# Quantised cross attention and a routed feed-forward layer on one core: column sums as one row, biases by single-word transfers, constant products on TensorE, a new order in the front

**Trace summary.** How to read it: one execution, slowest core, us unless ns; L and a number is a source line. 1 busy time by engine, 2 the same in 40 slices (tenths; PEclk the granted TensorE clock), 3 DMA queues, 4 the chain that set the end, 5 groups by cost and what they waited for, 6 DMA issues and landing times.

```text
span 321.0 us, 4577 instructions
## 1 busy us (share of the span) xinstructions
PE 301.7 (94%) x1804; PEld 149.1 (46%) x1804; DVE 197.0 (61%) x339; ACT 113.5 (35%) x128; POOL 13.9 (4%) x27
## 2 busy tenths in 40 slices
PE   0489999999999999999999999999999999999993
PEld 0234499644544446444444444444444444444441
DVE  4887999969498843765672444648645407135543
ACT  2787598589444495111016300146010000111000
POOL 2100120100002300000000000000000000000000
PEclk9999999999999999999999999999999999999999
DMA  7999708447801560001910006600000000000355
GB/s 257 414 325 344 246 3 244 152 108 198 284 2 21 112 131 2 2 0 37 382 43 0 0 2 202 256 2 0 0 0 0 2 0 3 1 0 2 132 204 195
DMA packets 34311, 34.55 MB, mean 108 GB/s; under 512 B 14789, under 2 KB 29165, under 8 KB 34285
## 3 DMA queue, kind: packets, MB, share of 16 engines
q1 hardware_dynamic: 34276, 34.20, 33.6%
q10 hardware_dynamic: 8, 0.00, 0.0%
HBM read 26.86 MB, written 4.19 MB: 97 GB/s over the span
## 4 chain that ended last, share of the span: by engine, by line
PE 85%; DVE 10%; POOL 1%; DMA 1%; issue 1%; ACT 1%; DVEq 0%
PE PS L1376 26%; PE PS L1197 19%; PE PS L1397 13%; PE PS L1238 13%; PE PS L1132 6%; DVE stats L683 3%; PE PS L1224 2%; PE PS L1210 2%; DVE X L754 2%; PE PS L1139 1%; POOL lnR L394 1%; DMA X<-in_x_dram 1%; DVE wrow L763 1%; PE PS L1245 1%; PE PS L1149 1%
## 5 line engine op out<-in xcount | busy, mean ns | idle before, releaser
L1197 PE MATMUL PS<-areaT,areaW 128*128 128x512 f16 x288 | 62.5, 379 | 0.0
L1197 PEld LDWEIGHTS PS<-areaT,areaW 128*128 128x128 f16 x288 | 28.1, 98 | 33.6
L1238 PE MATMUL PS<-SW,areaH 128*128 128x512 f16 x192 | 41.8, 379 | 0.0
L1397 PE MATMUL PS<-areaW,areaH 128*128 128x512 f16 x192 | 41.8, 379 | 0.0
L1376 PE MATMUL PS<-areaT,area 128*128 128x512 f16 x192 | 41.6, 379 | 0.0
L1376 PE MATMUL PS<-areaT,areaW 128*128 128x512 f16 x192 | 41.6, 379 | 0.0
L627 ACT ACTIVATE SA<-PS,ecol 128x512 f32<-128x512 f32 x8 | 5.5, 687 | 93.0 <-PE PS L1376 93.0
L1132 PE MATMUL PS<-area,areaQ 128*128 128x512 f16 x128 | 32.9, 409 | 3.1 <-DVE area L720 2.2
L1070 DVE SCALAR_TENSOR_TENSOR X<-PS,gcol,X 128x1024 f32<-128x1024 f32 (+1 forms) x18 | 21.0, 1164 | 15.8 <-PE PS L1397 15.8
L1376 PEld LDWEIGHTS PS<-areaT,area 128*128 128x128 f16 x192 | 18.8, 98 | 22.6
L1376 PEld LDWEIGHTS PS<-areaT,areaW 128*128 128x128 f16 x192 | 18.8, 98 | 22.7
(11 more groups left out here) (159 smaller groups left out, 289.2 us busy)
## 6 DMA issues: line engine op xcount, KB each, us to landing
areaT<-in_ctx_dram SPq DMA_DIRECT2D x12, 512.0 KB, 7.4
ring<-in_L_ffn_sw_dram SPq DMA_DIRECT2D x12, 512.0 KB, 6.0
X<-in_x_dram SPq DMA_DIRECT2D x8, 512.0 KB, 7.1
ring<-in_L_ffn_ew_dram SPq DMA_DIRECT2D x4, 1024.0 KB, 7.0
out_dram<-X SPq DMA_DIRECT2D x7, 512.0 KB, 2.6
ring<-in_ctx_dram SPq DMA_DIRECT2D x4, 512.0 KB, 4.1
wrow<-in_L_ffn_ew_dram SPq DMA_DIRECT2D x2, 1024.0 KB, 9.1
rows<-in_L_ffn_eb_dram SPq DMA_DIRECT2D x2, 512.0 KB, 9.0
```

The costliest lines, as they stand in the source:

```text
L1197: last = mm(PS[:, SU_BANK[half * SC + c] + w, lo:hi], SW[:, wp, 2 * c + w, k, :], XT[:, xp, k, tk], start=(k == 0 and n == 0), stop=(k == ...
L1238: last = mm(PS[:, pb + h, :], HT[:, hp, c, i * P:(i + 1) * P], SW3[:, wp, c, hs], start=(c == 0 and n == 0), stop=(c == SC - 1 and n == 2))
L1397: last = mm(PS[:, 2 * (i % 2) + h, :], HE[:, hp, c, i * P:(i + 1) * P], W3S[j][:, wp, c, hs], start=(c == 0 and n == 0), stop=(c == HC - 1 ...
```

**Timings so far.**

- time, median of 3 runs: 322.33 us (322.28 to 322.64)
- profiled execution: its own time: 322.68 us
- its span in the trace: 321.0 us
- TensorE busy: 301.7 us (94%)
- VectorE busy: 197.0 us (61%)
- ScalarE busy: 113.5 us (35%)
- mean granted TensorE clock: 0.998
- DMA packets, of these under 512 B: 34311, 14789

**Reference program.**

```python
def fake_quant(x, s, z):
    return (clip(round(x / s + z), 0, 255) - z) * s

# block 1: a product of two quantised operands, one batch after the other
x = x + tanh(g_xattn) * matmul(fake_quant(layernorm(x)), fake_quant(ctx_4096))   # ctx: (2, 1024, 1024)

# block 2: routed experts (2 of 16 for each token, by groups) and a shared expert
xt = layernorm(x).reshape(-1, 1024)
gate = top2_in_best_2_of_4_groups(softmax(xt @ router_w + router_b) + router_bias)
y = sum(gate[:, e] * ((silu(xt @ ew1[e] + eb1[e]) * (xt @ ew2[e] + eb2[e])) @ ew3[e] + eb3[e]) for e in range(16))
z = (silu(xt @ sw1 + sb1) * (xt @ sw2 + sb2)) @ sw3 + sb3        # inner width 512
x = x + tanh(g_ffn) * (y + z)
```

**Modification.**

1. Batch 1's column sums no longer enter by four products for each tile. Two products with a matrix of ones make one row (`column_row`, after the fifth tile's products), ScalarE scales it into RC, and VectorE adds RC to each of the four tiles (`add_columns`). Batch 0 keeps its column sums.
2. Batch 1's row sums are reductions on VectorE (`token_sum`) in place of 32 TensorE products.
3. The shared and the expert biases are written straight into their place along the partitions by transfers of single 4-byte words (1,024 and 8,192 words); TensorE's turns and VectorE's copies of them go. The expert ones are issued behind the last turned tokens, and VectorE scales them after it has listed the experts.
4. TensorE gets 114 products of two constant matrices (128x128, result unused) at six places of the front.
5. The order of the front changes on three engines: context row block 3 is quantised ahead of x tile 2, its clamp and its sum are apart, the fourth tile's turned rows are taken from the accumulator before context row block 5, tile 2's products go later.
6. The low halves of two of the shared down weights are made ahead of batch 1's last sums and the gate of the fourth up block, and ScalarE makes three high halves ahead of that block's silu.

```diff
--- before
+++ after
...
...
@@ -271,12 +272,11 @@
 
             for r in range(4):
                 load_chunk(r)
-            sp.dma_start(sbr[0:SC, :], sb1.rearrange("(c p) -> c p", p=P)).then_inc(sbr_in, 16)
-            sp.dma_start(sbr[SC:2 * SC, :], sb2.rearrange("(c p) -> c p", p=P)).then_inc(sbr_in, 16)
+            with nc.allow_non_contiguous_dma(reason="bias vectors laid along the partitions"):
+                for w, sbw in enumerate((sb1, sb2)):
+                    sp.dma_start(sbT[:, w, :], sbw.rearrange("(c p) -> p c", p=P)).then_inc(sb_in, 16)
             for i in range(TB, NT):
                 sp.dma_start(X[:, i, :], x_t[i]).then_inc(x_in[i], 16)
-            sp.dma_start(ebr[:, 0:INTER], eb1[:, :]).then_inc(eb_in, 16)
-            sp.dma_start(ebr[:, INTER:SI], eb2[:, :]).then_inc(eb_in, 16)
             sp.dma_start(rb[:, 0, :], router_b.partition_broadcast(P)).then_inc(bias_in, 16)
             sp.dma_start(rb[:, 1, :], router_bias.partition_broadcast(P)).then_inc(bias_in, 16)
             sp.dma_start(RW32[:, :, :], router_w.rearrange("(k p) e -> p k e", p=P)).then_inc(bias_in, 16)
@@ -311,9 +311,14 @@
                 load_chunk(r)
             for j in range(2):
                 sp.wait_ge(q1t_in[j], 32)
+            sp.wait_ge(rs_rdy, TB)
             sp.dma_start(SB3, sb3.partition_broadcast(P)).then_inc(sb3_in, 16)
             for i in range(TB, NT):
                 turn_tokens(i)
+            with nc.allow_non_contiguous_dma(reason="bias vectors laid along the partitions"):
+                for w, ebw in enumerate((eb1, eb2)):
+                    for c in range(HC):
+                        sp.dma_start(EBT[:, HC * w + c, :], ebw[:, c * P:(c + 1) * P].rearrange("e p -> p e")).then_inc(eb_in, 16)
 
 
             def load_up(a):
@@ -488,7 +493,7 @@
             def su_silu_of(u):
                 act.wait_ge(su_done, u + 1)
                 if u == 0:
-                    act.wait_ge(sbT_rdy, 2)
+                    act.wait_ge(sbT_rdy, 1)
                 if u >= 2:
                     act.wait_ge(su_lo, u - 1)
                 nc.scalar.activation(SA[:, u % 2, :], PS[:, SU_BANK[u], :], ACT.Silu,
@@ -511,11 +516,11 @@
             quant_x(1)
             quant_ctx(0, 2)
             evac_q1(1)
+            quant_ctx(0, 3)
             quant_x(2)
-            quant_ctx(0, 3)
             quant_ctx(0, 4)
+            evac_q1(2)
             quant_x(3)
-            evac_q1(2)
             quant_ctx(0, 5)
             gate_tanh()
             quant_ctx(0, 6)
@@ -553,12 +558,15 @@
             su_hi_of(2)
             quant_ctx(1, 6)
             quant_ctx(1, 7)
-            su_silu_of(3)
             hi_chunk("sw3", 0)
             hi_chunk("sw3", 1)
+            hi_chunk("sw3", 2)
+            su_silu_of(3)
             su_hi_of(3)
-            hi_chunk("sw3", 2)
             hi_chunk("sw3", 3)
+            act.wait_ge(cs_done, 1)
+            nc.scalar.activation(RC.rearrange("p (h n) -> p h n", h=2), PS[:, AT_BANK[NT - 1]:AT_BANK[NT - 1] + 2, :],
+                                 ACT.Identity, scale=cf[:, 5:6]).then_inc(rc_rdy, 1)
             for i in range(TB, NT):
                 ln_half(i)
                 ln_rows(i)
@@ -638,7 +646,7 @@
 
             act.wait_ge(gte_rdy, 1)
             act.wait_ge(el_rdy, 1)
-            act.wait_ge(ebt_rdy, 2)
+            act.wait_ge(ebt_rdy, 1)
             prepare(0, 0)
             n = expert_count(act)
 
@@ -712,6 +720,16 @@
                 dve.wait_ge(q1_T, i + 1)
                 v.tensor_copy(Q1T[:, i, :, :], bank16(2 + i % 2)).then_inc(q1_rdy, 1)
 
+            def clamp_only(k):
+
+                dve.wait_ge(c_int, k + 1)
+                v.tensor_scalar(Q2[:, k, :], QI[:, k % 2, :], QMAX, -HALF, ALU.min, ALU.add).then_inc(q2_rdy, 1)
+
+            def add_s2(k):
+
+                dve.wait_ge(q2_rdy, k + 1)
+                link(v.tensor_tensor(S2[:, :], S2[:, :], Q2[:, k, :], ALU.add))
+
             def clamp_ctx(b, k):
 
                 dve.wait_ge(c_int, b * KC + k + 1)
@@ -737,15 +755,21 @@
                 v.scalar_tensor_tensor(lo, ring[:, r % 4, :], WS, hi, ALU.mult, ALU.subtract).then_inc(sw_lo, 1)
 
             def row_terms(b):
-                dve.wait_ge(r1_done, b + 1)
-                v.tensor_scalar(r1[:, b * TB:(b + 1) * TB], PS[:, 3, 0:TB], cf[:, 7:8], cf[:, 6:7], ALU.mult, ALU.add)\
+                if b == 0:
+                    dve.wait_ge(r1_done, 1)
+                else:
+                    dve.wait_ge(rs_rdy, TB)
+                v.tensor_scalar(r1[:, b * TB:(b + 1) * TB], rs[:, :] if b else PS[:, 3, 0:TB], cf[:, 7:8], cf[:, 6:7], ALU.mult, ALU.add)\
                     .then_inc(r1_rdy, 1)
 
             def shared_biases():
 
-                dve.wait_ge(sb_T, 1)
-                v.tensor_copy(sbT[:, 0, :], PS[:, 3, 8:8 + SC]).then_inc(sbT_rdy, 1)
-                v.tensor_scalar(sbT[:, 1, :], PS[:, 3, 8 + SC:8 + 2 * SC], UPS, None, ALU.mult).then_inc(sbT_rdy, 1)
+                dve.wait_ge(sb_in, 32)
+                v.tensor_scalar(sbT[:, 1, :], sbT[:, 1, :], UPS, None, ALU.mult).then_inc(sbT_rdy, 1)
+
+            def token_sum(i):
+
+                v.tensor_reduce(rs[:, i - TB:i - TB + 1], QB[:, i % 2, :], AX, ALU.add).then_inc(rs_rdy, 1)
 
             def attend(i):
 
@@ -787,10 +811,8 @@
 
             def expert_biases():
 
-                dve.wait_ge(eb_T, 1)
-                pe_b = PS[:, 3, 64:64 + 2 * HC * E].rearrange("p (c e) -> p c e", c=2 * HC)
-                v.tensor_copy(EBT[:, 0:HC, :], pe_b[:, 0:HC, :]).then_inc(ebt_rdy, 1)
-                v.tensor_scalar(EBT[:, HC:, :], pe_b[:, HC:, :], UPS, None, ALU.mult).then_inc(ebt_rdy, 1)
+                dve.wait_ge(eb_in, 16 * 2 * HC)
+                v.tensor_scalar(EBT[:, HC:, :], EBT[:, HC:, :], UPS, None, ALU.mult).then_inc(ebt_rdy, 1)
 
             def small_work():
                 dve.wait_ge(rw_hi, 1)
@@ -908,18 +930,20 @@
             dve.wait_ge(x_in[3], 16)
             bn(3)
             clamp_x(2)
+            clamp_only(3)
             coefs(3, 1, cf[:, 3:4], None, sc6[:, 1:2])
-            clamp_ctx(0, 3)
+            add_s2(3)
             clamp_ctx(0, 4)
             clamp_x(3)
+            evac_q1(3)
             clamp_ctx(0, 5)
-            evac_q1(3)
             clamp_ctx(0, 6)
             clamp_ctx(0, 7)
             link(v.tensor_scalar(cf[:, 9:10], sc6[:, 3:4], -1.0, HALF, ALU.mult, ALU.add))
             dve.wait_ge(tanh_rdy, 2)
             link(v.tensor_scalar(cf[:, 4:5], cf[:, 0:1], sc6[:, 0:1], sc6[:, 2:3], ALU.mult, ALU.mult))
             link(v.tensor_scalar(cf[:, 7:8], cf[:, 4:5], cf[:, 9:10], None, ALU.mult))
+            link(v.tensor_scalar(cf[:, 5:6], cf[:, 4:5], cf[:, 8:9], None, ALU.mult))
             link(v.tensor_scalar(cf[:, 6:7], cf[:, 7:8], cf[:, 8:9], float(D), ALU.mult, ALU.mult))
             link(v.tensor_scalar(cf[:, 11:12], cf[:, 1:2], 1.0 / DNS, None, ALU.mult))
             attend(0)
@@ -963,6 +987,8 @@
             su_gate(1)
             su_low(0)
             su_low(1)
+            token_sum(TB)
+            token_sum(TB + 1)
             clamp_ctx(1, 0)
             clamp_x(TB + 2)
             clamp_ctx(1, 1)
@@ -975,16 +1001,24 @@
             su_low(2)
             for k in range(6, KC):
                 clamp_ctx(1, k)
+            lo_chunk("sw3", 0)
+            lo_chunk("sw3", 1)
+            token_sum(TB + 2)
+            token_sum(TB + 3)
             row_terms(1)
-            expert_biases()
             small_work()
             su_gate(3)
-            lo_chunk("sw3", 0)
+            lo_chunk("sw3", 2)
             su_low(3)
-            for c in range(1, SC):
-                lo_chunk("sw3", c)
+            lo_chunk("sw3", 3)
+            def add_columns(i):
+
+                dve.wait_ge(rc_rdy, 1)
+                link(v.tensor_tensor(X[:, i, :], X[:, i, :], RC[:, :], ALU.add))
+
             for i in range(TB, NT):
                 attend(i)
+                add_columns(i)
                 bn(i)
                 if i > TB:
                     ln2_lo(i - 1)
@@ -995,6 +1029,7 @@
             route()
             su_dve(SC)
             list_experts()
+            expert_biases()
 
             def add_shared_bias(i):
 
@@ -1112,9 +1147,18 @@
         @block.tensor
         def _(pe):
             mm = nc.tensor.matmul
+
+            def idle_products(n):
+
+                for _ in range(n):
+                    mm(PS[:, 7, 0:P], zeroh[:, :], onesh[:, :], start=True, stop=True)
+
+            pe.wait_ge(consts, 5)
+            idle_products(14)
             pe.wait_ge(ident_rdy, 1)
             pe.wait_ge(sc_wide, 1)
             nc.tensor.transpose(PS[:, 3, 16:20], scx[:, :], idf[0:4, 0:4]).then_inc(sc_T, 1)
+            idle_products(32)
             pe.wait_ge(ident_rdy, 2)
 
             def transpose_q1(i):
@@ -1129,8 +1173,17 @@
 
             def products(i, k):
                 for h in range(2):
```

(111 more changed lines are left out.)

**Estimate beforehand.** TensorE was taken to bound the kernel almost everywhere, VectorE and ScalarE only the front. Batch 1's 4.25 us and the front's 1.8 made 6.05, of which about 3.9 remained: 318.4 us, range 316.9 to 320.5.

**Effect.**

| | before | after |
|---|---|---|
| time, median of 6 runs | 322.79 us (322.28 to 323.03) | 317.19 us (316.83 to 317.54) |
| profiled execution: its own time | 322.68 us | 317.24 us |
| its span | 321.0 us | 315.4 us |
| TensorE busy | 301.7 us | 302.6 us |
| VectorE busy | 197.0 us | 206.3 us |

What follows compares the result with a forecast made beforehand.

Steps and rivals of the forecast that it cites:

- the front: Before batch 1: constant products cure TensorE's slow pace, ending VectorE's 1.49 us wait for a turn; 1.8 us gained in all.
- the term of batch 1: Batch 1: turns of expert biases, row sums and column sums leave TensorE, two new products come; 4.25 us relieved.
- the slack: Batch 1's last turned tokens: VectorE's four additions, 4.9 us, use up its lead over TensorE; about 3.9 of 6.05 us remain.
- The rival: Expert biases: 8,192 single words need 60 us instead of about 25, TensorE stands some 25 us, about 343 us; slower 0.08.

**Why the prediction was right, and where two of its steps missed.**

The forecast was 318.4 us, 3.9 less than before, range 316.9 to 320.5; measured were 317.19 us, 5.6 less.

**Main cause.** TensorE bounds the stretch from 50 us to the end, and the change takes about 4.2 us of work out of it. With batch 1's column sums put back on TensorE the kernel took 320.24 us, so the row in their place is worth 3.05 us: more than half of the 5.6. With the biases and the row sums put back on TensorE, the row kept, it took 318.93 us: 1.7 us. What is left, about 0.8 us by the times and 1.2 in the trace, is the front.

**Right: the term of batch 1.** The forecast counted 4.25 us of TensorE work that goes (0.35 for turns, 0.89 for row sums, 3.44 for column sums, less 0.43 for two new products). The traces bear it out: from the expert biases' turns to the shared down products TensorE took 18.43 us before (86.45 to 104.88) and 14.24 for the same stretch after (85.09 to 99.33), 4.19 less. The two runs that put the work back came out at 3.05 and 1.7 us (2.9 and 1.3 in the trace, at the start of the product that counts the experts' tokens, where 3.0 and 1.4 were counted, the latter with a turn of 0.16 us in the front that the forecast left out).

**Wrong in its mechanism: the front.** The step was that TensorE's slow pace holds up the fourth tile's turn, that the constant products cure it, and that 1.8 us follow. The pace did double, and it was not what held the turn. The constant products alone in the old kernel gave 322.90 us against 322.68 (ratio 1.0008, interval 0.9999 to 1.0017); without them the changed kernel lost 0.2 us, which is within the spread. The turn stood behind 14 products, and those behind ScalarE's copy of the third tile's turn, which ScalarE made only after quantising another tile. The chain of waits of before had said it:

```profile
20.68 0.60 ACT QI L427
...
21.83 1.01 ACT areaQ L472
...
22.89 3.20 PE PS L1132 x14
26.09 0.45 PE PS L1127 x8
```

That is ScalarE's quantisation, its copy, then 14 products at 0.23 us each, which is full pace already, then the turn. What moved is VectorE's first addition of the attention product, from 30.86 to 29.76 us, 1.1 us where the term was 1.8. The new order without the constant products has it at 30.14, the constant products without the new order at 30.93. So the order alone brought 0.7 us, and the pace 0.4 more, but only once the order was new.

**Wrong in size: the slack.** The step was that VectorE's four additions use up TensorE's slack at the router and that only 3.9 of 6.05 us remain. The price of an addition was right (1.22 us), and it is true that the slack is gone: the last turned tokens land at 123.01 us and TensorE takes them at 123.06. But only 0.2 us had to be given back, where the forecast gave back 2.15 (its own times, 125.2 in place of 128.95, would even make it 2.3). VectorE's last half ended at 118.19, and 120.2 had been set. That 120.2 is the old end, 116.56, with four additions, 4.9 us, and only 1.3 us for VectorE's coming earlier; the additions did cost this (from the first tile to the last half 27.4 us after, 22.4 before), but VectorE came to batch 1 3.4 us earlier, at 90.75 against 94.19. Two of its four reductions fell into a stretch where it had waited 2.7 us for ScalarE. The other two, with two weight halves, fill the 4.4 us in which it had waited for TensorE's row sums, so that only two halves in place of four are left behind the gate of the fourth up block. The slack had also been larger than the forecast read it: the last turned tokens were asked for at 128.41 us, the first of the last eight pairs, and not at about 127. What the moved halves are worth was shown by putting them back: VectorE then arrives at 92.40, TensorE waits 1.35 us, and the kernel takes 319.89 us. That kernel is the one the forecast described: its last low half ends at 119.83, its fourth evacuation at 124.59, and its next up products begin at 124.93. It costs even more (2.7 us in all), since behind the waits the granted clock averaged 0.56 and 0.59 over 4 us.

**The rival did not come.** It had the 8,192 words of the expert biases take 25 us, or in the bad case 60. The four transfers were issued from 119.8 to 124.0 and each had landed 4.1 to 5.0 us after its issue, so all by 129; VectorE used them at 143.3 without waiting.

In sum, by the trace: 3.0 for the column sums, 1.3 for the biases and row sums, 1.2 for the front's order and pace together, 0.2 given back at the router, 5.3 us at the counting product; the last 0.3 of the 5.6 lies behind it, where the kernels do the same work. Two misses of opposite sign (0.7 too much for the front, some 1.95 too much given back) make up most of the 1.7 us by which the gain of 5.6 passed the forecast's 3.9. The time came out only 1.2 us under 318.4, as the kernel before now took 322.79 us where the forecast started from 322.33. That the forecast came this close owes something to luck: with the front's term as forecast and the slack as measured it would have been about 316.5 us.

What stays open: the kernel without the constant products and the one with the old front order differ from the changed kernel by 0.2 and 0.6 us, with an uncertainty of some 0.8 and 0.5 us, so that the shares of order and pace are known from one trace each rather than from the times. And why the clock fell in the kernel with the halves in the old order was not tried; that the waits caused it is not shown: the changed kernel has a wait of 0.94 us at 35.7 us behind which the granted clock stays at 1.00.

**What to carry to other kernels.**

Where one engine bounds a long stretch, moving work from it to another is worth its full time only as long as the other arrives in time: compare the two arrival times at the next meeting point, and bring forward what the second engine can do early. In a front where engines wait for each other in turn, look in the chain of waits for what stands ahead of the late piece in program order; a slow pace elsewhere on that engine may only be turning into waits. The trace showed the 14 products at full pace before any run was needed.

**What the runs showed of the hardware.**

Single-word transfers were cheap here. The packets rose from 34311 to 43543, by 9,232 for 9,216 words, about one for each word. The Trainium skill, "DMA: Bandwidth & Descriptors", section "Rules for kernel authors", says that a last dimension that isn't contiguous is lowered to one descriptor for each element; the count agrees. From the first issue (119.8) to 129 us, 8,192 words took at most some 9 us, about 1.1 ns a word over all engines, where the mean packet of 50 ns on 16 engines would have made it 25 us.

In the kernel before, TensorE ran at about half its pace up to 22.8 us while the column of the granted clock read 1.00 (eight products of 512 columns in 3.59 us before, in 1.90 us with constant products ahead of them). The pace had to be read from the durations. The Trainium skill, "TensorE: Matmul & The Clock Gate", section "Wait — 56ns, not 53.3ns?", puts back-to-back products of 512 columns at 426.7 ns cold and 215.7 ns warm; the traces agree within some 5%, with 3.59 / 8 = 449 ns in the front and 3.48 / 16 = 218 ns in batch 1.

In one kernel short waits were followed by a loss of their own length: with 1.35 us of waits at the router (0.98 and 0.37) the granted clock averaged 0.56 and 0.59 between 124 and 128 us, and the next 72 products took 1.3 us longer. A single wait of 0.39 us there, in the kernel without the constant products, left it at 1.00. That the waits caused the fall was not tested.
